# Second half of a two-block transformer kernel: Strassen's seven products in the second matrix product, and first-product weights read back from memory for each group

**Trace summary.** The page is one execution under the profiler, slowest core; times in us unless marked ns, Lnnn a source line. Parts: engine busy times, 40 slices in busy tenths (PEclk is TensorE's granted clock), DMA queues, the critical chain, the costliest instruction groups (busy, mean ns, idle before and its releaser), DMA issues.

```text
span 1613.7 us, 33086 instructions
## 1 busy us (share of the span) xinstructions
PE 1455.9 (90%) x13380; PEld 917.0 (57%) x13490; DVE 727.7 (45%) x1590; ACT 581.4 (36%) x863; POOL 471.9 (29%) x619
## 2 busy tenths in 40 slices
PE   6568999999999988648999999999999999999995
PEld 3334555555555544326666676676666666766762
DVE  1236778878777876645552131131321411312202
ACT  1366766676676653224521202201112022021110
POOL 1247776667777654302110000000000000000100
PEclk9689999999999999859999999999999999999997
DMA  9322333333333222236621011011010010110101
GB/s 361 113 75 88 109 100 100 111 101 111 113 114 104 75 59 58 66 132 209 203 84 68 12 39 39 0 39 39 0 65 13 29 49 0 39 39 0 53 1 39
DMA packets 94845, 123.11 MB, mean 76 GB/s; under 512 B 13328, under 2 KB 71696, under 8 KB 94736
## 3 DMA queue, kind: packets, MB, share of 16 engines
q1 hardware_dynamic: 86672, 99.76, 19.6%
q10 hardware_dynamic: 8064, 21.85, 3.5%
HBM read 84.86 MB, written 18.87 MB: 64 GB/s over the span
## 4 chain that ended last, share of the span: by engine, by line
PE 47%; DMA 3%; DVE 3%; ACT 2%; issue 1%; POOL 0%; POOLq 0%; DVEq 0%; SPq 0%; ACTq 0%
PE ub L1389 23%; PE yb L1406 22%; PE xbank L1349 1%; DMA inv_up_or_beta<-in_up_w 1%; DMA x_tiles<-in_up_w 1%; DVE down_lo L1232 1%; PE lb L1369 1%; DVE xT L1225 0%; DVE st L1193 0%; DMA inv_up_or_beta<-in_down_w 0%; ACT hT L1168 0%; DVE hT L1265 0%; ACT hf L1164 0%; ACT rl L1160 0%; DMA inv_up_or_beta<-in_ln_beta 0%
## 5 line engine op out<-in xcount | busy, mean ns | idle before, releaser
L1265 DVE TENSOR_TENSOR hT<-hf,hT 128x512 bf16<-128x512 f32 x80 | 59.8, 747 | 539.1 <-ACT hT L1168 539.1
L1389 PE MATMUL ub<-xT,up_hi 128*128 128x256 bf16 x2048 | 254.9, 273 | 0.0
L1406 PE MATMUL yb<-down_hi,hT 128*128 128x512 bf16 x961 | 242.9, 380 | 3.3
L1389 PEld LDWEIGHTS ub<-xT,up_hi 128*128 128x128 bf16 x2048 | 200.4, 98 | 36.8
L1160 ACT ACTIVATE rl<-ub 128x512 f32<-128x512 f32 x64 | 38.1, 595 | 450.6 <-PE ub L1389 450.6
L414 POOL TENSOR_SCALAR kz<-kp,headmask 128x528 f32<-128x528 f32 (+1 forms) x256 | 181.6, 727 | 0.2 <-POOL kz L414 0.2
L1406 PEld LDWEIGHTS yb<-down_hi,hT 128*128 128x128 bf16 x1024 | 99.2, 98 | 104.4 <-issue 1.1
L1389 PE MATMUL ub<-xT,up_lo 128*128 128x256 bf16 x1024 | 132.7, 273 | 0.0
L1406 PE MATMUL yb<-down_lo,hT 128*128 128x512 bf16 x512 | 132.3, 381 | 0.0
L945 PE MATMUL pvbank<-vbd,probsT 128*32 128x68 f32 x4096 | 94.8, 230 | 23.2 <-DMA vbd<-vt 14.8
L1168 ACT ACTIVATE hT<-hf 128x512 bf16<-128x512 f32 x80 | 50.3, 629 | 167.1 <-DVE hf L1257 164.6
(11 more groups left out here) (209 smaller groups left out, 2311.9 us busy)
## 6 DMA issues: line engine op xcount, KB each, us to landing
vbd<-vt SPq DMA_DIRECT2D x512, 34.0 KB, 1.9
x_tiles<-x_scratch SPq DMA_DIRECT2D x32, 512.0 KB, 3.3
x_tiles<-in_x SPq DMA_DIRECT2D x16, 512.0 KB, 3.7
ctxa<-in_ctx SPq DMA_DIRECT2D x16, 512.0 KB, 4.9
ctxT<-in_ctxT SPq DMA_DIRECT2D x16, 512.0 KB, 4.3
ctxc<-in_ctx SPq DMA_DIRECT2D x16, 512.0 KB, 3.5
x_scratch<-x3o ACTq DMA_DIRECT2D x16, 512.0 KB, 3.0
out<-x_tiles ACTq DMA_DIRECT2D x16, 512.0 KB, 2.7
```

The costliest lines, as they stand in the source:

```text
L1265: dve.tensor_tensor(hT[s][:, 1, :], hf[:], hT[s][:, 0, :], ALU.subtract).then_inc(S["hid_lo"], 1)
L1389: ins = pe.matmul(ub[:, c % 2, W2 * b:W2 * b + W2], w[wa][:, k, c0 + P * b:c0 + P * b + P], xT[xa][:, k, :], start=(q == 0 and k == 0), st ...
L1406: ins = pe.matmul(yb[:, j, HALF * h:HALF * h + HALF], hT[c % 2][:, xa, W2 * b + P * j:W2 * b + P * j + P], w[wa][:, k0 + b, HALF * h:HALF ...
```

**Starting point.**

| what | value |
|---|---|
| time, median of 3 runs | 1617.68 us (1613.64 to 1618.42) |
| the profiled execution | 1615.84 us, span 1613.7 us |
| TensorE busy, whole span | 1455.9 us (90%) |
| VectorE / ScalarE / GpSimd busy | 727.7 / 581.4 / 471.9 us |
| `first` (L1389) and `second` (L1406) in the chain of waits | 23% and 22% of the span |
| HBM read / written | 84.86 / 18.87 MB |

**Computes.**

```python
x = x + tanh(g_xattn[0]) * L0_xattn(ctx, ctx, layernorm(x))       # first half
x = x + tanh(g_ffn[0])   * L0_ffn(layernorm(x), ...)              # first half
x = x + tanh(g_xattn[1]) * L1_xattn(layernorm(x), ctx, ...)       # first half
# second half:
n = layernorm(x)
top2 = sum(top_k(n @ gate_w, 2).values)                 # gate_w 1024 x 8
h = relu(n @ up_w) ** 2                                 # up_w 1024 x 2048
lat = (n @ fc1_w) * top2                                # fc1_w 1024 x 512
y = h @ down_w + lat @ (expert_w @ fc2_w)               # 2048 x 1024 and 512 x 1024
x = x + tanh(g_ffn[1]) * layernorm(y, ln_gamma, ln_beta)
```

**Change tried.**

`second` now computes, for a chunk of 256 hidden values, 256 rows and 1024 columns, Strassen's seven products of 128 x 128 by 128 x 512, each as three bf16 matmuls, into seven PSUM banks that add up over the ten chunks. VectorE forms the sums of hidden blocks for every chunk and, at the end of a group, puts the two tiles of `y` together from the seven banks in SBUF. `first` and the transposes of the rows share the eighth bank. The seven weight combinations, high and low, fill SBUF (`down_parts`), so the weights of `first` no longer stay there: group 0 splits them chunk by chunk into a ring of two 1 MB buffers and stores each chunk to `first_scratch`, and every later group reads all ten chunks back into the ring. The up chunks 0 and 1 come first, then the latent ones, then the rest. ScalarE, and no longer VectorE, copies the transposed rows out of PSUM. The loop over groups is written out.

```diff
+            M4, M3, M1, M2, M5, M7, M6 = range(7)
+            TURN = (M5, M2, M3, M4, M7, M6, M1)
...
+            dn = sb("down_parts", [P, NC, 2 * NS * HALF], BF16)
+            dnw = dn[:].rearrange("p c (n s m) -> p c n s m", n=2, s=NS)
...
+                def t_in(c):
+                    if positive(c):
+                        sp.wait_ge(S["t_sum_dve"], 3 * c)
+                        sp.wait_ge(S["t_sum_pool"], 2 * c)
+                        sp.wait_ge(S["t_lo_dve"], 3 * c - 1)
+                    for n in range(2):
+                        sp.dma_start(ta[n], t_source(c, n)).then_inc(ta_in[n], 16)
+                def u_in(c):
+                    if positive(c - 2):
+                        sp.wait_ge(S["u_lo_dve"], c - 2)
+                        sp.wait_ge(S["u_lo_pool"], c - 2)
+                    for n in range(2):
+                        sp.dma_start(ubs[n], u_source(c, n)).then_inc(ub_in[n], 16)
+                def u_out(c):
+                    if c >= 2:
+                        sp.wait_ge(S["u_lo_dve"], c - 1)
+                        sp.wait_ge(S["u_lo_pool"], c - 1)
+                    sp.dma_start(first_dram[c], ring[c % 2][:].rearrange("p k n -> p (k n)")).then_inc(ring_out[c % 2], 16)
+                def ring_load(g, c):
+                    sp.wait_ge(S["first_done"], g * NC + c - 1)
+                    if g == 1 and c < 2:
+                        sp.wait_ge(ring_out[c], 16 * (NC // 2))
+                    sp.dma_start(ring[c % 2][:].rearrange("p k n -> p (k n)"), first_dram[c]).then_inc(ring_in[c % 2], 16)
...
+                u_in(2)
+                u_out(0)
+                u_out(1)
+                rows_in(2)
+                for c in range(NC):
+                    if c < NC - 1:
+                        t_in(c + 1)
+                    if c < NC - 2:
+                        u_out(c + 2)
+                    if c < NC - 3:
+                        u_in(c + 3)
+                    if c == 5:
+                        rows_in(3)
+                    if c >= NC - 2:
+                        ring_load(1, c + 2 - NC)
+                sp.wait_ge(S["t_sum_dve"], 3 * NC)
+                sp.wait_ge(S["t_sum_pool"], 2 * NC)
+                sp.wait_ge(S["t_lo_dve"], 3 * NC)
...
+                            rows_in(2 * g + 2)
+                        if c < NC - 2:
+                            ring_load(g, c + 2)
+                        elif g < G - 1:
+                            ring_load(g + 1, c + 2 - NC)
+                        if c == 1:
+                            residual_in(2 * g - 1)
...
+                def t_sums(c):
+                    for n in range(2):
+                        pool.wait_ge(ta_in[n], 16 * (c + 1))
+                    if positive(c):
+                        pool.wait_ge(S["t_lo_pool"], 2 * c)
+                    if c == NC - 1:
+                        pool.wait_ge(S["x_norm"], 4)
+                    to = t_temps(c)[2]
+                    for n in range(2):
+                        pool.tensor_tensor(to[:, HALF * n:HALF * n + HALF], ta[n][:, 0:HALF], ta[n][:, HALF:D], ALU.add) \
+                            .then_inc(S["t_sum_pool"], 1)
+                def t_low(c):
+                    temps = t_temps(c)
+                    for n, (s, src) in enumerate(((0, temps[0]), (5, temps[2]))):
+                        pool.wait_ge(S["t_hi"], 5 * c + (3 if s == 0 else 5))
+                        pool.tensor_tensor(dnw[:, c, 1, s:s + 2, :], src.rearrange("p (s m) -> p s m", s=2),
+                                           dnw[:, c, 0, s:s + 2, :], ALU.subtract).then_inc(S["t_lo_pool"], 1)
+                def u_low(c):
+                    pool.wait_ge(S["u_hi"], 2 * (c - 1))
+                    pool.tensor_tensor(rings[c % 2][:, 1, 4:8, :], ubs[1], rings[c % 2][:, 0, 4:8, :], ALU.subtract) \
+                        .then_inc(S["u_lo_pool"], 1)
...
+                def t_high(c):
...
+                    act.activation(dnw[:, c, 0, M5, :], ta[0][:, HALF:D], ACT.Copy).then_inc(S["t_hi"], 1)
+                    act.wait_ge(S["t_sum_dve"], 3 * c + 2)
+                    act.activation(dnw[:, c, 0, 0:2, :], temps[0].rearrange("p (s m) -> p s m", s=2), ACT.Copy) \
+                        .then_inc(S["t_hi"], 1)
+                    act.wait_ge(S["t_sum_dve"], 3 * c + 3)
+                    act.activation(dnw[:, c, 0, M1, :], temps[1], ACT.Copy).then_inc(S["t_hi"], 1)
+                    act.wait_ge(S["t_sum_pool"], 2 * c + 2)
+                    act.activation(dnw[:, c, 0, 5:7, :], temps[2].rearrange("p (s m) -> p s m", s=2), ACT.Copy) \
+                        .then_inc(S["t_hi"], 1)
+                def u_high(c):
+                    act.wait_ge(S["first_done"], c - 1)
+                    act.wait_ge(ring_out[c % 2], 16 * (c // 2))
+                    for n in range(2):
+                        act.wait_ge(ub_in[n], 16 * (c - 1))
+                        act.activation(rings[c % 2][:, 0, 4 * n:4 * n + 4, :], ubs[n], ACT.Copy).then_inc(S["u_hi"], 1)
...
+                    if CH[c][0] == "latent":
+                        dve.wait_ge(S["first_done"], n + 1)
+                        dve.wait_ge(S["rwb_ready"], g + 1)
+                        dve.wait_ge(S["hid_hi"], 2 * n)
+                        dve.wait_ge(S["hid_lo"], 2 * n)
+                        dve.tensor_tensor(hf[:, 0:HALF].rearrange("p (b n) -> p b n", b=2), ub[:].rearrange("p (b n) -> p b n", b=2),
+                                          rwb[:].unsqueeze(1).broadcast_to([P, 2, W2]), ALU.mult).then_inc(S["ub_read"], 1)
+                    hidden_ready(dve, g, c)
+                    dve.tensor_tensor(hf[:, 4 * P:6 * P].rearrange("p (a n) -> p a n", a=2),
+                                      hf[:, 2 * P:4 * P].rearrange("p (a n) -> p a n", a=2),
+                                      hf[:, P:2 * P].unsqueeze(1).broadcast_to([P, 2, P]), ALU.add).then_inc(S["sums"], 1)
+                    dve.tensor_tensor(hf[:, 6 * P:7 * P], hf[:, 2 * P:3 * P], hf[:, 0:P], ALU.add).then_inc(S["sums"], 1)
+                    dve.tensor_tensor(hf[:, 7 * P:9 * P].rearrange("p (a n) -> p a n", a=2),
+                                      hf[:, 0:4 * P].rearrange("p (a n) -> p a n", a=4)[:, 0:4:3, :],
+                                      hf[:, P:3 * P].rearrange("p (a n) -> p a n", a=2), ALU.subtract).then_inc(S["sums"], 1)
...
+                def put_together(g):
+                    a, b = xnf[:, 0:HALF], xnf[:, HALF:D]
+                    left, right = slice(0, HALF), slice(HALF, D)
+                    todo = ((yx[0][:, right], M3, a, ALU.add, None), (yx[1][:, left], M4, b, ALU.add, None),
+                            (a, M4, a, ALU.subtract, 1), (b, M3, b, ALU.subtract, 2),
+                            (a, M7, a, ALU.add, 3), (b, M6, b, ALU.add, 4),
+                            (yx[0][:, left], M1, a, ALU.add, 5), (yx[1][:, right], M1, b, ALU.add, 6))
+                    for n, (to, m, other, op, after) in enumerate(todo):
+                        if m == M1:
+                            dve.wait_ge(S["second_done"], (g + 1) * NC)
+                        else:
+                            dve.wait_ge(S["m_done"], (NS - 1) * g + TURN.index(m) + 1)
+                        if n < 2:
+                            dve.wait_ge(S["m_copied"], 2 * g + n + 1)
+                        if g < G - 1 and n in (0, 1, 7):
+                            dve.wait_ge(S["xT_done"], 4 * g + (6, 7, 0, 0, 0, 0, 0, 8)[n])
+                        if after is not None:
+                            dve.wait_ge(S["asm"], 8 * g + after)
+                        dve.tensor_tensor(to, mb[:, m, :], other, op).then_inc(S["asm"], 1)
...
+                def second(g, c, i0=0, i1=NS):
...
+                    for i in range(i0, i1):
+                        m = TURN[i]
+                        if c == 0 and m == M1:
+                            pe.wait_ge(S["rwb_ready"], g + 1)
+                        for q, (xa, wa) in enumerate(PARTS):
+                            ins = pe.matmul(mb[:, m, :], hT[c % 2][:, xa, P * m:P * m + P], dnw[:, c, wa, m, :],
+                                            start=(c == 0 and q == 0), stop=(c == NC - 1 and q == 2))
+                        if i == NS - 1:
...
+                for g in range(G):
+                    first(g, 0)
+                    logits(g)
+                    first(g, 1)
+                    broadcast(g)
+                    for c in range(2, NC):
+                        second(g, c - 2)
+                        first(g, c)
+                    for b, (c, i0, i1) in enumerate(((NC - 2, 0, 3), (NC - 2, 3, NS), (NC - 1, 0, 3), (NC - 1, 3, 5))):
+                        second(g, c, i0, i1)
+                        if g < G - 1:
+                            rows(g + 1, b)
+                    second(g, NC - 1, 5, NS)
```

(261 more changed lines are left out.)

270 lines of the change are left out of this document (110 added, 160 removed).

**Estimate beforehand.** From the second group on TensorE alone was taken to set the time, with group 0 paying for loads and preparation. Sum: 1617.7 - 41 (later groups) + 3 (end) + 23 (group 0) = 1603 us, range 1580 to 1636.

**Effect.** The kernel now needs 0.96% more time.

The kernel takes 1630.71 us (median of 3, 1629.96 to 1631.17) against 1617.68 us before: ratio 1.0096, 95% interval 1.0078 to 1.0113 (the two medians alone divide to 1.0081). It is slower by about 13 us, some 1%, and the interval lies clear of 1. The forecast was 1603 us, faster; the measured time lies within its range of 1580 to 1636 us, but on the other side of the kernel before.

A forecast was written before the change was run, and what follows sets the result against it.

The forecast's parts named there:

- Later groups: From the second group on, 21 matmuls issued for 24 save 6.4 us per group, less 0.5 us allowed; seven groups save about 41 us.
- The end behind the last matmul: After the last group the assembly of the seven banks stands open, adding some 3 us.
- Reading the weights back: Later groups reload first weights from memory; the prediction gave this no term in its sum.
- Group 0: First group, which prepares the weights: some 142 us instead of 119.3, a loss of about 23 us.
- a turn: One chunk's preparation in group 0: queue transfer, latency and two GpSimd instructions like the 2.12 us row, about 16 us.
- the queue's 9.6 + 2 us: Group 0, per chunk: 3.1 MB through one full queue at 328 GB/s take 9.6 us, plus about 2 us latency.
- the lead-in and the end of the group: Group 0 outside its seven turns: the lead-in and the last three products, counted within the 142 us.
- The other way out: Group 0: 1 KB rows at two thirds rate, engines waiting in turn, 22 us per chunk, about 1640 us; slower overall 0.22.
- The lower clock: In group 0 TensorE, idle for a third of it, may be granted a lower clock; no size given.

**Why the prediction was wrong.**

**The main cause: VectorE and GpSimd block each other while group 0 prepares the weights.** With GpSimd's two-input instructions of that group replaced by writes of zeros, everything else as in the changed kernel, the time was 1591.8 instead of 1630.7 us, 39 us less and 1.5% under the kernel before; the group itself went from 175.3 to 139.0 us. VectorE's part of the first weights, 128 x 1024, fell from 3.14 us to 1.22, its halves of 512 from as much as 2.61 to 0.68. That part of GpSimd's own time went too in this run is not the reason: with its share moved to VectorE, so that one engine did the work of two, the same rows were as short and the time was 1610.2 us, 20 us less than with GpSimd's help.

- **Later groups (forecast 41 us less): right.** Three matmuls in 24 fewer took a group from 108.1 to 101.45 us. Groups 1 to 7 and their last matmuls gained 35.4 + 7.6 = 43.0 us. Group 1 gained only 2, with group 0's layernorm in its opening.
- **The end behind the last matmul (forecast 3 us more): 1.1 us.**
- **Reading the weights back (forecast free, in that no term stood for it): right.** In a run that read back only 64 of 4096 columns a later group took the same time, 101.46 us.
- **Group 0 (forecast 23 us more, 142 us in all): 56 us more, 175.3 in all. Here the forecast failed.** The sum for one chunk's preparation, a turn, was 9.6 us for the bytes of one queue, 2 us of latency and two GpSimd instructions at 2.12 us, as they stood in a kernel where GpSimd had at most one of them per chunk. It gave VectorE no time at all and took the two engines to work side by side. In the changed kernel VectorE's lengthened instructions and the waits between them held some 12 us of most turns, and a load 4 to 7. A turn was 18.3 us, not 16; seven of them took 127.0 us, not 112, and the lead-in and the end of the group 48.3, not 30. Without the blocking a turn was 14.5 us: VectorE's instructions held 3.0, and the issuing and landing of stores and loads most of the other 11.4, so the queue's 9.6 + 2 us were about right. That the group then took 139.0 us, so near the 142, is in part luck: seven turns took 97.9 us and the lead-in and the end 41.1, so the one was put too high and the other too low. The term for the blocking, some 36 us of group 0, was missing.
- **The other way out (1640 us by slow stores and loads of 1 KB rows, with the engines waiting on one another): near in time, and half of it in cause.** The engines did wait on one another, but through the blocking. Slow transfers were not seen: the DMA engines were 0.55 busy between 740 and 800 us, at 188 GB/s. Cutting the store and the read-back alone gave 11 us, cutting the loads of second weights alone 12 us, each less than a third of what freeing VectorE from GpSimd gave. With the blocking away the cut of store and read-back gave more, 17.7 us, and the time then was 1574.1 us.

The lower clock that the forecast thought possible came, but nothing points to it as the main cause: TensorE was granted 0.80 of full speed between 740 and 800 us (0.99 before), in a stretch whose chain of waits holds hardly a matmul, and in the run with zeros the same stretch had 0.89. What it cost by itself no run shows.

The profile of before held the warning. Its timeline in group 0, where GpSimd splits up weights:

```profile
734.56 2.12 POOL L1113 TENSOR_TENSOR up_lo<-inv_up_or_beta,up_hi 128x1024 bf16<-128x1024 f32 x1 [24.32 <-ACT up_hi L1145]
735.03 2.20 DVE L1265 TENSOR_TENSOR hT<-hf,hT 128x512 bf16<-128x512 f32 x1 [2.38 <-ACT hT L1168]
```

VectorE's low part of 512 elements, which takes 0.69 us in the later groups (mean 693 ns), took 2.20 us, 1.6 us of them until GpSimd's instruction ended; the mean of the ten in group 0 was 1127 ns. The change put five such GpSimd instructions into each chunk, up from at most one, beside seven of VectorE's.

The Trainium skill says this on its page "SBUF — State Buffer", section "SBUF: two separate sides": VectorE and GpSimd share a pair of ports as an exclusive lock, which a VectorE instruction with two SBUF inputs contends for against a GpSimd instruction that reads SBUF, and the loser waits for the whole of the other's instruction. The traces agree: 2.61 and 3.14 us beside GpSimd's subtractions, 0.68 and 1.22 us beside its writes of zeros.

**What to carry to other kernels.**

Before adding elementwise work to VectorE and GpSimd in the same stretch, look for a VectorE row whose mean is longer there than elsewhere in the kernel, and price the two engines' two-input work as a sum and not side by side. A change that saves on every pass can lose it in the one pass that prepares its operands: price that pass engine by engine, each one's work in its order. When one constraint goes, expect the next just behind it: here the single queue took back part of what the engines gave.

**What the hardware showed.**

GpSimd's help made the preparation slower than VectorE alone: 175.3 us for group 0 with it, 160.2 without (714.47 to 874.69 us in that run). GpSimd loses as well, with 2.57 to 3.10 us for a subtraction that took 2.12 us in the kernel before. The two need not take turns one by one: a subtraction of GpSimd's that started at 733.95 us took 6.00, while VectorE, with its work ready, ran five rows at their undisturbed 0.68 and 1.21 us. GpSimd's writes of zeros, 0.95 us for 1024 bf16 elements, did not lengthen VectorE's instructions; a GpSimd instruction that reads a single tensor was not tried. And 32 KB loads issued behind first-weight loads in the same queue landed after a median of 4.3 to 4.5 us, no sooner than the 512 KB ones did with the store cut (3.6 to 4.4 us); with no such load ahead of it, one landed after 2.01 us.
